# The keys of attention 1 go through DRAM only from layer 0's feed-forward on, and experts 4 to 7 are loaded one at a time

## What was changed

The first store of attention 1's keys waits for layer 0's first "up" step; the other stores and the placements stand behind it, in the scheduler's order as on the SyncE queue. Experts 4 to 7 wait for expert i - 1 in place of i - 2, so that one at a time is under way. The scheduler is told of both, so orders of other steps may move.

```diff
+SINGLE = 4
...
-        add(("expert", i), ("expert", i - 2) if i >= 2 else None,
+        add(("expert", i), ("expert", i - (1 if SINGLE <= i < NE else 2)) if i >= 2 else None,
...
-            add(("k_store", a, part), (name, a), us=1.25, lag=0.5, kb=(384.0, 256.0, 128.0)[part])
+            add(("k_store", a, part), (name, a), ("up", 0, 0, 0) if a == 1 and part == 0 else None, us=1.25, lag=0.5, kb=(384.0, 256.0, 128.0)[part])
...
-                    sp.wait_ge(*signals.weights((i - 2) // NE, (i - 2) % NE))
+                    last = i - 1 if SINGLE <= i < NE else i - 2
+                    sp.wait_ge(*signals.weights(last // NE, last % NE))
...
             def k_store(a, part):
                 sp.wait_ge(*done(("k_high", "k_mid", "k_low")[part], a))
+                if a == 1 and part == 0:
+                    sp.wait_ge(*done("up", 0, 0, 0))
```

## The computation

```python
x = x + _L0_xattn_ref(_layernorm(x), ctx_1024, mask, Wq, Wk, Wv, Wo)
x = x + _L0_ffn_ref(_layernorm(x), ...)              # 8 experts, 128 -> 512 -> 128, top 2
x = x + _L1_xattn_ref(ctx_1024, _layernorm(x), ...)  # keys and values from ctx
x = x + _L1_ffn_ref(_layernorm(x), ...)

# an attention: keys depend on its weights and its source, split into 16 heads of 8
k = split_heads(source @ Wk.T + bk)
attn = softmax(q @ k.T * scale)
out = (attn @ v) @ Wo.T + bo

# layer 0's feed-forward, for each expert e: gates[e] * (gelu(xe @ w1[e].T + b1[e]) @ w2[e].T + b2[e])
```

## Where the time went without the edit

| what | value |
|---|---|
| measured, median of 3 | 287.11 us |
| the profiled execution itself | 284.4 us, span 282.6 us on core 0 |
| spans of the eight cores | 276.0 to 282.6 us |
| TensorE busy (PE) | 261.1 us, 92% |
| VectorE, ScalarE, GpSimd busy | 186.2, 163.0, 64.8 us |
| TensorE in the chain that ended last | 65% |
| DMA moved | 24.21 MB, mean 86 GB/s |
| stores of attention 1's keys issued (core 0) | 21.3 to 27.3 us |
| placements of attention 1's keys issued (core 0) | 27.5 to 33.8 us |
| first scores of attention 1 (core 0) | 80.7 us |

### Profiler output for the unedited kernel

One profiled execution on the slowest core, in us unless ns is written; L12 is line 12 of the kernel. 1 busy time (PEld: TensorE's weight loads), 2 busy tenths in 40 slices (PEclk: granted clock), 3 DMA queues, 4 the chain that ended last, 5 costly groups with the idle time before them and its releaser, 6 DMA issues.

```text
span 282.6 us, 8465 instructions; the slowest of 8 cores (276.0 to 282.6 us)
## 1 busy us (share of the span) xinstructions
PE 261.1 (92%) x3202; PEld 199.0 (70%) x3215; DVE 186.2 (66%) x596; ACT 163.0 (58%) x345; POOL 64.8 (23%) x161
## 2 busy tenths in 40 slices
PE   7998969999999989999999999999979987887993
PEld 4645637999976757999985636999746663643893
DVE  2699873566359995468698593787896834663223
ACT  2948885656675769432346767533475781462562
POOL 8173120115002118513012011451021111020200
PEclk9999995999999999999999999999977999999998
DMA  3478964990768300000338000003600000000000
GB/s 91 118 239 223 240 141 116 237 287 13 246 209 232 71 2 21 21 1 2 108 120 270 12 0 2 2 3 148 225 0 2 2 3 1 2 2 0 2 0 9
DMA packets 11814, 24.21 MB, mean 86 GB/s; under 512 B 2768, under 2 KB 6496, under 8 KB 11488
## 3 DMA queue, kind: packets, MB, share of 16 engines
q1 hardware_dynamic: 11488, 23.55, 29.2%
q10 hardware_dynamic: 288, 0.13, 0.2%
HBM read 21.25 MB, written 2.42 MB: 84 GB/s over the span
## 4 chain that ended last, share of the span: by engine, by line
PE 65%; DVE 14%; issue 11%; ACT 3%; POOL 3%; DMA 2%; SPq 1%; POOLq 0%; DVEq 0%; ACTq 0%
PE PS L1635 18%; PE PS L1646 12%; PE PS L1583 10%; DVE NM L1226 7%; PE PS L1563 5%; PE PS L1543 4%; PE PS L1515 3%; PE PS L1560 3%; DMA M<-in_mask 2%; PE PS L1592 1%; PE PS L1445 1%; PE PS L1482 1%; ACT PT L1032 1%; PE PS L1605 1%; DVE SEEN L1223 1%
## 5 line engine op out<-in xcount | busy, mean ns | idle before, releaser
L1032 ACT ACTIVATE PT<-PS 128x1024 f32<-128x1024 f32 (+2 forms) x72 | 65.5, 944 | 12.3 <-PE PS L1563 8.7
L1226 DVE TENSOR_REDUCE NM<-PS 128x1 f32<-128x512 f32 (+1 forms) x96 | 55.6, 637 | 2.2 <-PE PS L1543 2.0
L1646 PE MATMUL PS<-W,H 128*128 128x128 f32 (+1 forms) x352 | 49.0, 280 | 0.3 <-ACT H L1056 0.2
L1635 PE MATMUL PS<-XNT,W 128*128 128x128 f32 (+1 forms) x384 | 49.1, 277 | 0.0
L1635 PEld LDWEIGHTS PS<-XNT,W 128*128 128x128 f32 (+1 forms) x384 | 45.4, 188 | 1.3 <-DVE X L1346 0.5
L1646 PEld LDWEIGHTS PS<-W,H 128*128 128x128 f32 (+1 forms) x352 | 43.6, 192 | 1.1 <-DVE H L1330 0.5
L1583 PE MATMUL PS<-PT,V 128*32 128x128 f32 (+3 forms) x1088 | 37.2, 279 | 3.4 <-issue 2.7
L1056 ACT ACTIVATE H<-PS,C 128x128 f32<-128x128 f32 x96 | 27.2, 372 | 13.9 <-PE PS L1635 9.4
L1583 PEld LDWEIGHTS PS<-PT,V 128*32 128x32 f32 x1088 | 28.6, 113 | 8.5 <-issue 4.5
L924 POOL CAST HQ<-NM 128x4 bf16<-128x4 f32 x36 | 7.8, 216 | 103.5 <-DVE NM L1226 51.8
L1061 ACT ACTIVATE HG<-PS 128x256 f32<-128x256 f32 x40 | 15.1, 382 | 28.1 <-PE PS L1635 26.1
(11 more groups left out here) (191 smaller groups left out, 326.7 us busy)
## 6 DMA issues: line engine op xcount, KB each, us to landing
W<-in_we SPq DMA_DIRECT2D x16, 512.0 KB, 4.9
W<-in_we SPq DMA_DIRECT2D x8, 544.0 KB, 5.1
W<-in_we SPq DMA_DIRECT2D x8, 384.0 KB, 3.6
k_rows<-KPARTS SPq DMA_DIRECT2D x6, 192.0 KB, 3.1
KOPS<-k_rows SPq DMA_DIRECT2D x6, 192.0 KB
WA<-in_wattn SPq DMA_DIRECT2D x4, 256.0 KB, 6.1
k_rows<-KPARTS SPq DMA_DIRECT2D x6, 128.0 KB, 5.0
KOPS<-k_rows SPq DMA_DIRECT2D x6, 128.0 KB
```

The lines of the kernel that those rows point to most:

```text
L1032: act.activation(o, x, ACT.Exp, scale=SCALE).then_inc(*ends("exps"))
L1226: dve.tensor_reduce(m, x, AX.X, ALU.max).then_inc(*ends("maxima"))
L1635: ins = pe.matmul(o[0:z, tile(2 * i + j)], W[:, wslot(l, e), w:w + z], x, start=True, stop=True)
L1646: ins = pe.matmul(bank("y", l, t, e)[:, 0:P], H[0:z, v % 4, j, :], W[0:z, wslot(l, e), w:w + P], start=(c == 0), stop=(c == last_chunk(l)) ...
```

## Expected

TensorE was taken to bound the kernel, with DMA mattering where it holds TensorE up. Core 0 could gain 5.2 us, but core 6 capped the gain at 3.6 us; 2.7 us taken gave 284.4 us, range 281.8 to 287.7 us.

## On the chip

Change in run time: -1.1%.

| | before | after |
|---|---|---|
| median of 20 executions each | 286.61 us (282.73 to 304.26) | 282.88 us (280.35 to 284.82) |
| ratio to before, 95% interval | | 0.989 (0.9858 to 0.9922) |
| spans of the eight cores, profiled execution | 276.0 to 282.6 us | 275.6 to 278.6 us |

The kernel became about 1.1% faster; disturbed executions (the 304.26 us is one) are left out of the ratios. On another chip, later, the same pair gave 282.65 against 284.16 us and a ratio of 0.994 (0.990 to 0.998). The two estimates of the gain are 1.1 and 0.6%; their intervals together reach from 0.2 to 1.4%.

A forecast was written before the change was run, and what follows sets the result against it.

The forecast's parts named there:

- a pause with no semaphore behind it: Core 0, TensorE, 39.62 to 42.44 us: 2.41 us idle, read as instructions arriving late behind data; may shrink and not vanish.
- the slowest core limits the gain: Core 6, 280.8 us with a 1.8 us pause, keeps later clock losses, stays near 279.0 us; gain 3.6 us at most.
- takes 1.5 MB, the twelve transfers of attention 1's keys: In 21 to 38 us: all these transfers leave the stretch, about 7 us of traffic at 240 GB/s, to 47 us and later.
- Nearly empty: DMA queue where the pause near 40 us came: should be nearly empty after the change; engines had been full in 28 to 35 us.
- the clock term: Core 0, after the pause: 6.2 busy us at clock 0.55 instead of 1.00, about 2.8 us to gain.
- the share of the gain: Whole kernel: 2.7 us taken of at most 3.6 us, as the pause may shrink and not vanish.
- the sum: Core 0: 2.4 us of pause and about 2.8 us of clock loss, together 5.2 us to gain.
- the moved traffic does no harm in the feed-forward: From 47 us: moved keys find room; the opposite case, a new pause with clock drop, gives about 289.5 us; slower 0.14.
- the gap: DMA in 63 to 70 us: only 26 GB/s, room for moved traffic, while TensorE is busy for 7.00 of 7.00 us.

## Review

### Why the prediction was right, and which of its steps were not

**The cause.** The main cause of the gain is that TensorE stops less for its own instructions, above all that it no longer stops near 40 us. Before, one packet of its own instructions (16,384 bytes, a block) started to move only at 36.8 to 39.8 us, behind the data of the first attention; TensorE stopped inside a group of 32 matmuls for 1.24 to 2.41 us on all eight cores, and on three of them the clock fell as well (to 0.55 in 42 to 49 us on core 0). After the change the block started at 33.1 to 36.2 us and no core paused. The proof is the kernel that moves 768 KB of keys late and the same 768 KB early too: the pause was back, 0.96 to 2.06 us on seven cores and 2.71 us, one block later, on the eighth, and its executions took 1.7 us longer than those of the kernel that moves these keys late and nothing else, in which no core paused near 40 us. The Trainium skill, Runtime: NRT & Kernel Launch, "Instruction fetch mechanics", says that a sequencer streams its instructions in 16 KiB blocks through a DMA queue of its own, and that the cost is mostly hidden; the trace agrees with the blocks (26 packets of 16,384 bytes), and here the cost was not hidden.

**How much of the time this explains.** Measured from attention 2's masked keys to attention 1's first masked maximum, the pause and its clock losses had cost 1.2 to 4.4 us, 2.6 us in the mean of the cores: the stretch took 41.2 to 44.5 us before and 40.0 or 40.1 us on every core after. The rest of the kernel gave about 1.0 us back, 200.5 us before and 201.5 us in both profiles after, as more cores lost clock near 204 us (below). The mean span fell by 1.4 us, of which the keys' transfers alone gave 1.2 us in the same session. But the metric is the slowest core, and there the transfers alone gave 0.998 and 0.999 of the time before, not clear of noise. The rest, 1.3 us, came only when experts 4 to 7 were loaded one at a time as well, and that part of the cause stays open.

**Right: a pause with no semaphore behind it was read as instructions arriving late, and forecast to go or shrink.** It went on all cores: the stretch from attention 2's masked keys to the first expert matmul, 7.20 to 10.15 us before, took 6.06 or 6.07 us everywhere. The reading itself holds beyond this one: in eight profiles 43 pauses of this kind, of 0.4 us or more, all stand at the border of a block of 256 instructions and end 1.3 to 1.7 us after an instruction packet's end.

**Right in kind, with luck in the number: the slowest core limits the gain.** The prediction took 5.2 us for core 0 but let core 6 set the floor at 279.0 us, as it would keep its later clock losses. Core 0 ended at 277.1 us, core 6 at 278.1 us, and the slowest span fell by 4.0 us, from 282.6 to 278.6 us. But core 6 did not keep them: before, its clock had also fallen at 95 us, behind a second pause of 0.95 us, and both are gone. Core 7 stood at 280.8 us too and was not considered. And the slowest core after, core 4, had been one of the fastest (276.4 us) and now lost clock at 204 us. These are two single executions; over many the slowest span fell by 1.8 us (282.05 to 280.21 us).

**Wrong: "takes 1.5 MB, the twelve transfers of attention 1's keys" out of the stretch.** The title and the text on the change took all keys to move, with the other stores behind the first. They do not: the wait is on the high part's store only, and the SyncE order puts mid and low ahead of it. Four transfers moved, 768 KB, and they went to 43 us, not 47; at 240 GB/s the 1.5 MB would have made 6.4 us, not 7. The DMA share of core 0 in 28 to 35 us fell only from 0.99 to 0.85. "Nearly empty" just ahead of the pause holds for core 0 (0.06 in 35 to 38 us) and not for the others, 0.34 to 0.85. That was still enough. Moving all twelve took the share in 28 to 35 us to 0.45 and the stretch to 6.05 us, no shorter. What tells the kernels with the pause from those without it is the share in 35 to 38 us, just ahead of it: 0.81 to 0.92 in the mean of the cores in the three kernels that pause there, 0.33 to 0.46 in the three that don't. With the keys' transfers moved alone the share in 28 to 35 us was still 0.97 on core 0.

**Too large: the clock term, 2.8 us on core 0.** Up to attention 1's first masked maximum core 0 took 44.46 us before and 40.02 us after, 4.44 us less, of which 2.41 us are the pause; the clock had cost the other 2.0 us. Multiplying TensorE's busy time by the clock it lacked probably counts matmuls that would have waited for other engines anyway; that was not tested.

**Near in size, by two errors against each other: the share of the gain.** The prediction kept 2.7 of 3.6 us, 0.9%, as the pause might only shrink. It vanished; but part of the time came back as later clock losses and later pauses, which the sum put at nothing. The measured gain is 1.1% and, on the second chip, 0.6% (3.7 and 1.5 us in the medians). 284.4 us lies 1.5 us above the measured 282.88 us.

**Right for the wrong reason: the moved traffic does no harm in the feed-forward.** With DMA at 0.84 in 63 to 70 us, and at 1.05 with all keys late, TensorE stayed busy for 7.00 of 7.00 us. The prediction trusted in the gap; but even full engines didn't matter. The likely reason is that TensorE gets through its blocks slower there: those of core 0 before started at 39.8, 45.1, 55.4 and 67.9 us. That was not tested by itself.

**Missed: the next pause, at 91 us.** With the keys' transfers moved alone, seven of sixteen cores in two profiles paused for 0.95 to 2.32 us in attention 1, where before one of eight had (0.95 us), and the ratio was only 0.998 and 0.999. In two profiles of the whole change two of sixteen cores paused there for over 1 us, three more for 0.40 to 0.48 us. One core did so for 1.50 us with only the experts paced, and two with the keys moved at both times. Such a pause goes with being the slowest core: of the six profiles with one of 0.9 us or more, the slowest core was one of those that had it in five, and its clock had fallen behind the pause (0.57 to 0.68 in 93 to 101 us). So loading experts 4 to 7 one at a time, which alone gave nothing measurable (0.999), seems to keep part of the gain by sparing cores this pause. How it acts 50 us later isn't shown. In SyncE's order the transfers of attention 3's keys, which run at 80 to 90 us, stand one expert load earlier with it, and that part was not run by itself.

**Open.** In the second half the clock fell at about 204 us on seven of eight cores of the changed kernel's first profile and on five of eight of its second, against three of eight before. It fell there on five of eight with all keys late, five of sixteen with the keys' transfers moved alone, one of eight with only the pacing and six of eight with the keys moved at both times, so no single part of the change goes with it. One core with and one without that drop, cores 4 and 7 of the changed kernel, windows 205 to 210 us:

```profile
205.00:210.00 5.00, 4.65 (x59) 2.92 (x59) 3.90 (x9) 2.71 (x4) 0.83 (x4) 0.50 0.00 0
```

```profile
205.00:210.00 5.00, 4.49 (x92) 2.98 (x94) 4.74 (x11) 3.74 (x7) 0.82 (x4) 1.00 0.01 3
```

It costs about 2 us of the core's span: from attention 1's first masked maximum to the end cores with neither it nor a pause on the way take 199.3 to 199.8 us in every kernel, and those with it alone mostly 201.4 to 201.9 us (202.1 us on core 4, which had also paused for 0.40 us). No DMA is near it. Whether the change makes it more frequent isn't settled by so few profiles.

### What to carry to other kernels

A pause in the middle of a group of equal matmuls, put down to "issue", is worth a look at the DMA view: find the packets of the instruction queue and see whether one ended 1 to 2 us before the engine went on. Counting instructions between two such pauses is a second test: here the counts differ by multiples of 256, within one. If both fit, thin the traffic just ahead of that packet, where TensorE runs many short instructions (here the share in the 3 us ahead of it told the kernels apart, not that of the 7 us before), and move the bytes to a stretch of few long ones, where in this kernel full DMA engines cost nothing. Then look for the next such block, and judge by the spans of all cores, as the slowest one alone hides a gain of 1 us under clock losses of 2 us.

### What the runs showed of the hardware that was not expected

- TensorE waits on after its instructions have arrived, with the DMA engines nearly idle: on core 0 before, the packet ended at 40.99 us and the matmuls went on at 42.44 us, with 10 packets in 39 to 40 us and one in 40 to 41 us. Over all 43 pauses it went on 1.3 to 1.7 us after the packet's end, and the packet took 0.9 to 1.8 us itself. Measured from each core's KEYS<-KEEP step, 3.3 us ahead of the block's first instruction, blocks that ended up to 2.1 us later made the stretch at most 0.12 us longer, one that ended 2.3 us later cost 0.49 us, two that ended 2.7 us later 0.77 and 0.96 us, and those that ended 3.1 to 4.3 us later 1.24 to 2.41 us. So here a block had to have ended some 1.2 us ahead of its first instruction.
- At each pause the block that TensorE needed was the one that had just arrived: it had no further blocks in store.
- A pause of about 2 us cost the clock on some cores and not on others: with only experts 4 to 7 paced, 2.14 us without a drop (core 2, 1.00 in 40 to 50 us), 1.86 us with one (core 5, 0.83).
